# DeepFM on one core: a new order of VectorE's and ScalarE's work, and 384 embedding rows fetched one by one from SyncE's queue

**Profile.** One profiled execution on the slowest core, in us unless ns is written; L12 is line 12 of the kernel. 1 busy time (PEld: TensorE's weight loads), 2 busy tenths in 40 slices (PEclk: granted clock), 3 DMA queues, 4 the chain that ended last, 5 costly groups with the idle time before them and its releaser, 6 DMA issues.

```text
span 392.7 us, 5446 instructions
## 1 busy us (share of the span) xinstructions
PE 377.2 (96%) x1770; PEld 327.2 (83%) x1770; DVE 338.6 (86%) x354; ACT 246.2 (63%) x425; POOL 286.1 (73%) x308
## 2 busy tenths in 40 slices
PE   3999999999999999999999999999999998998994
PEld 2888888888888888888888888888888886767762
DVE  6699999989969797897969979698897899899953
ACT  5897865966538773576739656397565728551352
POOL 5777777777777777777777777777777777777750
PEclk9999999999999999999999999999999999999999
DMA  7833327333353225423263342733336222222220
GB/s 226 208 81 28 27 15 196 28 27 27 43 172 37 29 14 118 106 27 30 15 191 33 27 28 14 196 29 29 27 33 185 12 16 13 16 14 14 14 15 0
DMA packets 17157, 23.17 MB, mean 59 GB/s; under 512 B 6117, under 2 KB 16215, under 8 KB 16218
## 3 DMA queue, kind: packets, MB, share of 16 engines
q0 software_dynamic: 9536, 5.05, 22.8%
q1 hardware_dynamic: 7592, 17.76, 14.5%
HBM read 22.75 MB, written 0.04 MB: 58 GB/s over the span
## 4 chain that ended last, share of the span: by engine, by line
PE 83%; DVE 12%; issue 4%; ACT 1%; DMA 1%; DVEq 0%
PE cand L780 39%; PE cand L783 39%; DVE masked L398 2%; DVE pick_sums L439 1%; DVE pick_sums L453 1%; DVE picks L406 1%; DVE picks L458 1%; DVE gates L373 1%; DVE pick_sq L461 1%; PE cand L822 1%; DMA idx_raw<-sparse 1%; PE cand L829 1%; PE bank_b L800 1%; PE bank_b L822 1%; DVE last_picks L406 1%
## 5 line engine op out<-in xcount | busy, mean ns | idle before, releaser
L322 POOL DMA_INDIRECT rows<-table,row_idx x298 | 285.1, 957 | 93.5 <-issue 71.0
L780 PE MATMUL cand<-high,gates 128*128 128x462 f32 x826 | 313.5, 380 | 0.4 <-DVE gates L373 0.4
L783 PE MATMUL cand<-low,gates 128*128 128x462 f32 x826 | 309.5, 375 | 0.0
L780 PEld LDWEIGHTS cand<-high,gates 128*128 128x128 f32 x826 | 156.9, 190 | 22.1 <-issue 3.6
L783 PEld LDWEIGHTS cand<-low,gates 128*128 128x128 f32 x826 | 156.6, 190 | 20.2 <-issue 1.9
L406 DVE TENSOR_REDUCE picks<-masked 128x66 f32<-128x924 f32 x56 | 107.6, 1921 | 1.9
L398 DVE TENSOR_TENSOR masked<-cand,mask 128x924 f32<-128x924 f32 x58 | 64.8, 1118 | 30.6 <-PE cand L783 30.3
L628 ACT ACTIVATE gates<-distance,one 128x512 fp32r<-128x512 bf16 (+1 forms) x120 | 78.6, 702 | 0.0
L620 ACT ACTIVATE distance<-codes,minus_key 128x512 bf16<-128x512 f16 (+1 forms) x116 | 76.2, 705 | 0.1
L373 DVE TENSOR_SCALAR gates<-bank_a,key_of 128x512 fp32r<-128x512 f32 (+1 forms) x90 | 61.0, 730 | 1.9 <-ACT bank_a L614 1.9
L595 ACT CAST high<-stage 128x462 fp32r<-128x462 f32 (+2 forms) x52 | 31.0, 596 | 35.6 <-DMA stage<-tabs 35.5
(11 more groups left out here) (89 smaller groups left out, 98.6 us busy)
## 6 DMA issues: line engine op xcount, KB each, us to landing
stage<-tabs SPq DMA_DIRECT2D x7, 1617.0 KB
rows<-table,row_idx POOLq DMA_INDIRECT x298, 3.2
codes<-codes_dram SPq DMA_DIRECT2D x28, 128.0 KB
stage<-tabs SPq DMA_DIRECT2D x7, 231.0 KB, 4.5
idx_raw<-sparse SPq DMA_DIRECT2D x1, 208.0 KB, 2.5
w_sb<-w2t SPq DMA_DIRECT2D x1, 128.0 KB
dense_sb<-dense_cols SPq DMA_DIRECT2D x1, 120.0 KB
xT<-dense_rows SPq DMA_DIRECT2D x1, 112.0 KB
```

The source lines that it names most:

```text
L322: pool.indirect_dma_start(out=rows[t % RING][:, g * W:(g + 1) * W], out_offset=None, in_=table[:, :], in_offset=bass.IndirectOffsetOnAxis( ...
L780: first = nc.tensor.matmul(to, gate, high[f % 2][:, k, :], start=(k == 0), stop=False)
L783: last = nc.tensor.matmul(to, gate, low[f % 2][:, k, :], start=False, stop=(k == CHUNKS - 1))
```

**Starting point.**

| what | value |
|---|---|
| time, median of 3 | 395.13 us |
| time of the profiled execution, its span | 394.47 us, 392.7 us |
| busy: PE, VectorE, ScalarE, GpSimd | 96%, 86%, 63%, 73% of the span |
| granted TensorE clock | 9 of 9 in nearly all 40 slices |
| TensorE, 60 to 110 us | 239 matmuls begun, busy 50.00 of 50.00 us |
| TensorE, 310 to 340 us | 132 matmuls begun, busy 28.59 of 30.00 us |
| TensorE, 360 to 375 us | 70 matmuls begun, busy 13.37 of 15.00 us |
| VectorE, 310 to 340, 340 to 360, 360 to 375 us | busy 28.84, 19.18, 12.97 us |
| last matmul of the last job | begins at 383.3 us |
| gathers by GpSimd | 298, mean 957 ns each |

**Computes.**

```python
sp_emb = emb_tables[fidx, sp_input]              # 2048 x 26 x 32
lin_vals = lin_tables[fidx, sp_input, 0]         # 2048 x 26
lin_output = ds_input @ lin_w.T + lin_b + jnp.sum(lin_vals, axis=1, keepdims=True)
s = jnp.sum(sp_emb, axis=1)
bi_pooled = 0.5 * (s * s - jnp.sum(sp_emb * sp_emb, axis=1))
x = jnp.concatenate([bi_pooled, ds_input], axis=1)
h = jax.nn.relu(x @ w1.T + b1)
h = jax.nn.relu(h @ w2.T + b2)
out = jax.nn.sigmoid(h @ fw.T + fb + lin_output)
```

**Patch.**

- VectorE's gates: two of seven chunks in the last four jobs instead of three; ScalarE makes the fifth.
- VectorE's order: tile 11 is summed one turn earlier (turn 23), tile 12 stays in turn 26 but between the two picks, and tile 13, in turn 27, comes ahead of `add_lin`. The last chunk of a field's table is split ahead of the gates. The mask of blocks 1 to 3 is made in three instructions instead of one.
- `xT` loses its 32 zero rows (47 rows instead of 79), and with them the memset; scaling `w1` moves to turn 5.
- In the last but one job TensorE's four network steps stand one or two chunks earlier. ScalarE's `relu2` of two late groups stands ahead of work on the last tiles.
- The last field of tiles 3, 6 and 10 is no longer gathered by GpSimd: SyncE reads 20 indices at a time into registers and issues a DMA of one row (132 bytes) for each, in a turn behind a job's load of codes; 7 turns a tile, 384 rows in all. Three more small VectorE instructions clamp their indices at the start.

```diff
+    BY_ROW = [3, 6, 10]
+    PF = [GF[t] - (t in BY_ROW) for t in range(TILES)]
+    ROWS_AT = [5, 12, 20]
+    TURN_ROWS = 20
...
-    DVE_GATES = 3
-    ACT_GATES = CHUNKS - DVE_GATES
+    DVE_GATES = [3] * (NJ - 4) + [2] * 4
+    ACT_GATES = [CHUNKS - n for n in DVE_GATES]
...
-    TILE_AT = {2 * t + 2: t for t in range(TILES - 3)}
+    TILE_AT = {2 * t + 2: t for t in range(TILES - 5)}
+    TILE_AT[NJ - 7] = TILES - 5
+    TILE_IN = {NJ - 4: TILES - 4, NJ - 3: TILES - 3}
...
-    AT_A = {(2, 4): TURN, (3, 0): L1A, (3, 2): L1B, (3, 5): L2}
+    AT_A = {(2, 3): TURN, (2, 6): L1A, (3, 1): L1B, (3, 4): L2}
...
         @block.sync
...
+            def load_rows(n, p0):
+                t = BY_ROW[n]
+                if p0 == 0:
+                    sp.wait_ge(one_step, 3)
+                    if t >= RING:
+                        sp.wait_ge(reduced, 2 * (t - RING + 1))
+                p1 = min(p0 + TURN_ROWS, P)
+                _, at = nc.values_load_multi_w_load_instructions(
+                    one_idx[n:n + 1, p0:p1], engines=[mybir.EngineType.SP], min_val=0, max_val=F * CATS - 1,
+                    skip_runtime_bounds_check_because="one_idx is clamped")
+                for p in range(p0, p1):
+                    sp.dma_start(rows[t % RING][p:p + 1, PF[t] * W:GF[t] * W], table[bass.DynSlice(at[p - p0], 1), :]
+                                 ).then_inc(one_by_one[t % RING], 16)
+            turns = {ROWS_AT[n] + p0 // TURN_ROWS: (n, p0) for n in range(len(BY_ROW)) for p0 in range(0, P, TURN_ROWS)}
             for j in range(1, 4):
                 load_codes(j)
             for f in range(1, MMF):
                 sp.wait_ge(low_made, casts_until(f - 1, CHUNKS - 1))
                 sp.dma_start(stage[:, :], tabs[f, :, :]).then_inc(stage_in, 16)
                 for j in range(FIRST_OF[f - 1] + 4, min(FIRST_OF[f] + 4, NJ)):
-                    sp.wait_ge(distance_made, (j - 2) * ACT_GATES)
+                    sp.wait_ge(distance_made, ACT_UNTIL[j - 2])
                     sp.wait_ge(key_copied, j - 3)
                     load_codes(j)
+                    if j in turns:
+                        load_rows(*turns[j])
...
         @block.vector
...
             for j in range(NJ - 2):
                 pick(j, 0)
                 if j - 1 in SUMMED_OF:
                     b = SUMMED_OF.index(j - 1)
                     sum_pick_squares(b, 0, TB, MMF, b + 1)
-                make_gates(j + 2, 0, DVE_GATES)
-                if (j, 0) in CHUNK_AT:
+                if (j, 0) in CHUNK_AT and CHUNK_AT[j, 0][1] == CHUNKS - 1:
                     low_chunk(*CHUNK_AT[j, 0])
+                if j == NJ - 4:
+                    sum_tile(TILE_IN[j])
+                make_gates(j + 2, 0, DVE_GATES[j + 2])
+                if (j, 0) in CHUNK_AT and CHUNK_AT[j, 0][1] < CHUNKS - 1:
+                    low_chunk(*CHUNK_AT[j, 0])
+                if j == NJ - 3:
+                    sum_tile(TILE_IN[j])
                 if j in HIDDEN:
                     add_lin(HIDDEN[j])
-                if j == NJ - 3:
-                    sum_tile(B0 - 1)
                 pick(j, 1)
...
         @block.scalar
...
             square_sums(E_G)
+            relu2(A_G)
             act.wait_ge(gathered[LAST % RING], gathered_until(LAST) - 16 * (GF[LAST] - SPLIT))
             square_rows(LAST, LAST, 0, SPLIT)
-            relu2(A_G)
             relu1(E_G, 0)
             relu1(E_G, 1)
             sigmoid(A_G)
+            relu2(E_G)
             square_last(TB + 1, TB + 2)
-            relu2(E_G)
```

More of the change, by code:

```diff
@@ L5, with build_deep_fm @@
 from contextlib import ExitStack
-def build_deep_fm(nc, dense_rows, dense_cols, sparse, cols, table, tabs, w1x, w2t, b2c, fwc, linw, out):
+def build_deep_fm(nc, dense_rows, dense_cols, sparse, cols, singles, table, tabs, w1x, w2t, b2c, fwc, linw, out):
     fp32 = mybir.dt.float32
@@ L45, in build_deep_fm @@
     GMAX = max(GF)
+    BY_ROW = [3, 6, 10]
+    PF = [GF[t] - (t in BY_ROW) for t in range(TILES)]
+    ROWS_AT = [5, 12, 20]
+    TURN_ROWS = 20
     SQ, SUM, BOTH = slice(0, E), slice(E, 2 * E), slice(E, E + W)
     LIN = slice(2 * E, 2 * E + 1)
+    X_PAIRS, X_LIN, X_DENSE = slice(0, E), slice(E, W), slice(W, X)
     V = E + W
@@ L78, in build_deep_fm @@
     CANDS = 3
+    DVE_GATES = [3] * (NJ - 4) + [2] * 4
+    ACT_GATES = [CHUNKS - n for n in DVE_GATES]
+    DVE_UNTIL = [sum(DVE_GATES[:j]) for j in range(NJ + 1)]
+    ACT_UNTIL = [sum(ACT_GATES[:j]) for j in range(NJ + 1)]
     FIRST_OF = [min(j for j, (g, t) in enumerate(JOBS) if g == f) for f in range(MMF)]
@@ L93, in gathered_until, with rows_until @@
     def gathered_until(t):
-        return 16 * sum(GF[u] for u in range(t % RING, t + 1, RING))
+        return 16 * sum(PF[u] for u in range(t % RING, t + 1, RING))
+    def rows_until(t):
+        return 16 * P * sum(u in BY_ROW for u in range(t % RING, t + 1, RING))
     def codes_until(j):
@@ L116, in build_deep_fm @@
     LET = [0] + list(itertools.accumulate(LET_OF[j] for j in range(NJ) for _ in range(SIZE[j] * len(HALVES))))
-    assert 10 * AHEAD + LET[-1] > 10 * sum(GF)
+    assert 10 * AHEAD + LET[-1] > 10 * sum(PF)
     def begun_until(n):
@@ L146, in build_deep_fm @@
         sums = sb("sums", [P, 3, V])
+        one_raw = sb("one_raw", [len(BY_ROW), P], i32)
+        one_wrap = sb("one_wrap", [len(BY_ROW), P], i32)
+        one_idx = sb("one_idx", [len(BY_ROW), P], i32)
         col_raw = sb("col_raw", [R, P], i32)
@@ L152, in build_deep_fm @@
         codes = [sb(f"codes{k}", [P, N], fp16) for k in range(3)]
-        distance = sb("distance", [P, ACT_GATES, N], bf16)
+        distance = sb("distance", [P, max(ACT_GATES), N], bf16)
         gates = sb("gates", [P, SLOTS, N], f32r)
@@ L176, in build_deep_fm @@
         ident16 = sb("ident16", [P, P], fp16)
-        xT = sb("xT", [X, B])
+        x_and_y = sb("x_and_y", [2 * E + 1, B])
+        xT = x_and_y[0:X, :]
+        y = x_and_y[2 * E:2 * E + 1, 0:2 * N].rearrange("p (k n) -> p k n", k=2)
         w1_sb = sb("w1_sb", [X, H1])
@@ L188, in build_deep_fm @@
         sum_sq = sb("sum_sq", [2 * E, N])
-        y = sb("y", [1, 2, N])
         cand = [pb(f"cand{k}", [P, 2, N]) for k in range(CANDS)]
@@ L217, in build_deep_fm @@
         mask_made = sem("mask_made")
-        x_rest_made = sem("x_rest_made")
+        w1_scaled = sem("w1_scaled")
         high_made = sem("high_made")
@@ L239, in build_deep_fm @@
         gathered_end = sem("gathered_end")
+        one_in = sem("one_in")
+        one_step = sem("one_step")
+        one_by_one = [sem(f"one_by_one{k}") for k in range(RING)]
         squared = sem("squared")
@@ L265, in _ @@
             sp.dma_start(codes_dram, col_code[:, :]).then_inc(codes_out, 16)
-            sp.dma_start(xT[V:X, :], dense_rows).then_inc(weights_in, 16)
+            sp.dma_start(xT[X_DENSE, :], dense_rows).then_inc(weights_in, 16)
             sp.dma_start(w1_sb[:, :], w1x).then_inc(weights_in, 16)
@@ L272, in _ @@
             sp.dma_start(dense_sb[:, :, :].rearrange("p t d -> p (t d)"), dense_cols).then_inc(weights_in, 16)
+            sp.dma_start(one_raw[:, :], singles).then_inc(one_in, 16)
             sp.wait_ge(codes_out, 16)
@@ L287, in _ @@
                 for j in range(FIRST_OF[f - 1] + 4, min(FIRST_OF[f] + 4, NJ)):
-                    sp.wait_ge(distance_made, (j - 2) * ACT_GATES)
+                    sp.wait_ge(distance_made, ACT_UNTIL[j - 2])
                     sp.wait_ge(key_copied, j - 3)
                     load_codes(j)
+                    if j in turns:
+                        load_rows(*turns[j])
+            for j in range(NJ, max(turns) + 1):
+                load_rows(*turns[j])
             for m in range(len(GROUPS)):
@@ L315, in _ @@
                 pool.nop(nofuse=True)
-                for g in range(GF[t]):
-                    n = sum(GF[:t]) + g
+                for g in range(PF[t]):
+                    n = sum(PF[:t]) + g
                     if begun_until(n) > 0:
@@ L354, in find_subs, with make_mask @@
                                                ALU.add).then_inc(sub_step, 1)
-            def make_mask(b0, b1):
-                t = slice(b0 * TB, b1 * TB)
-                c = slice(b0 * TB * MMF, b1 * TB * MMF)
+            def make_mask(b):
+                t = slice(b * TB, (b + 1) * TB)
+                c = slice(b * TB * MMF, (b + 1) * TB * MMF)
                 nc.vector.tensor_tensor(mask[:, t, :, :].rearrange("p t f s -> p (t f) s"),
-                                        sub_of[:, c].unsqueeze(2).broadcast_to([P, (b1 - b0) * TB * MMF, J]),
-                                        sub_id[:, :].unsqueeze(1).broadcast_to([P, (b1 - b0) * TB * MMF, J]),
+                                        sub_of[:, c].unsqueeze(2).broadcast_to([P, TB * MMF, J]),
+                                        sub_id[:, :].unsqueeze(1).broadcast_to([P, TB * MMF, J]),
                                         ALU.is_equal).then_inc(mask_made, 1)
@@ L396, in pick @@
```

(80 more changed lines are left out.)

**Predicted.** TensorE was taken as the limit for most of the span, with only its late waits removable: 395.1 - 2.8 (two waits for VectorE) - 0.5 (relu2 at the end) = 391.8 us, range 389.8 to 394.8 us.

**Effect.** Run time stayed within half a per cent, down by 0.37%.

The changed kernel takes 393.36 us (median of 10 runs, 393.06 to 393.63) against 394.73 us for the kernel before in the same comparison (10 runs, 394.19 to 395.54): a ratio of 0.9963, 95% interval 0.9953 to 0.9973. It is faster by 1.4 us, where 3.3 us were forecast, and it lies inside the forecast range. The profiled execution took 393.02 us with a span of 391.2 us (before: 394.47 and 392.7 us).

The account below looks back on a forecast made before the run.

Parts of the forecast that it names:

- Two waits of TensorE, 1.4 us each: TensorE's last jobs, waiting for VectorE's xT and for its sums of squares: both go, 2.8 us.
- VectorE's pick that ran late: VectorE's pick at 356.19 us was to begin some 3 to 4 us earlier, as soon as TensorE ends its job.
- no idle time from 312 us up to that pick: VectorE falls behind from 312 us: tile 11's sum, three gates at 0.69 us, then no idle time until 356.19 us.
- one VectorE gate less in each of four turns: VectorE's late stretch: one gate taken from each of four turns, 2.4 us, the last of half width.
- ScalarE has room for one more gate a turn: ScalarE can take the gate moved from VectorE in each turn; no cost was counted.
- Nothing in the change shortens: TensorE for most of the span: a job of 56 matmuls takes 11.7 us, and the change does not shorten it.
- only its waits near the end can go: TensorE is the limit for most of the span; only its waits near the end can be saved.
- ScalarE's relu2 near the end no longer behind the last pick: Kernel's end: relu2 stops waiting behind the last pick, whose place in TensorE's wait was 1.8 us; 0.5 us counted.
- SyncE's row loads keep pace: SyncE's queue: 20 rows take 9.4 us, an estimated 11 us with the indices, just inside a job of 11.7 us.
- the fear: SyncE: 0.7 us a row, 14.4 us a turn, 38 us behind over 14 turns, some 20 beyond its lead; about 410 us.
- the three gathers fewer: GpSimd: three gathers fewer end no wait of the path, so no gain was counted.

**Why the prediction was right in its direction and wrong in its size.**

The main cause of the measured outcome: the new order of the tile sums takes about 2.9 us of waiting from TensorE near the end, and the cut of layer 1's input from 79 to 47 rows costs TensorE 1.9 us of that again. With the rows put back to 79 and all else as changed the kernel took 391.48 us, against 393.36 as changed and 394.73 before.

- **Two waits of TensorE, 1.4 us each, were to go (2.8 us).** Right. They are gone from the waits, and at the two places the lead over the kernel before grows by 1.3 and 1.6 us. VectorE's pick that ran late, at 356.19 us, begins at 352.89. One reading on the way was wrong: VectorE was said to have no idle time from 312 us up to that pick, and it waited 1.20 us for ScalarE at 340.51 us. So by the traces tile 11 made the first wait only; ahead of the second it was the sum of tile 12 (1.28 and 1.26 us from 344.53 us).
- **It was put down to tile 11, to tile 12 and to one VectorE gate less in each of four turns (2.4 us).** The tiles are right, the gates are not needed: with the third gate back on VectorE the kernel took 393.05 us, and the two waits stayed away. "ScalarE has room for one more gate a turn" failed by a little: with the fifth gate its `relu2` kept TensorE waiting 0.30 us ahead of one layer 3, and with four gates that wait is gone.
- **"Nothing in the change shortens" a job of TensorE, "only its waits near the end can go".** This is the step that failed: it asked what could get shorter, not what could get longer. The sum had no term for layer 1 over 47 rows instead of 79, as if cutting zero rows were free. Of the six layer 1 matmuls woven into the last full jobs, five take 0.38 to 0.40 us more with 47 rows than with 79 and all else as changed (1.68 us against 1.28 from the last chunk matmul ahead of it to the second behind), at 512 columns and at 256 alike, and one 0.14 us more: 2.1 us by these numbers, 1.9 us in the median times. It shows in none of TensorE's waits, since it counts as busy there; it shows only in the spacing of the matmuls, and in the weight load, which starts 0.31 to 0.33 us late and no longer ahead of its matmul. Padded with zeros to 65 rows the kernel took 391.51 us; padded to 64, the layer ran as with 47 (that kernel took 399.22 us, since its first codes came late). The Trainium skill, page "TensorEngine Tiling (Array Packing)", section "Key Properties", says that changing the tiling mode drains TensorE, and its section "Available Configurations" lists modes of 64 rows beside the full 128. The step between 64 and 65 rows and the gaps on both sides of the layer agree with that; no row names the mode, so that this is the reason is argued, not shown. The Trainium skill, page "TensorE: Matmul & The Clock Gate", section "Why this matters for your kernels", says that one matmul over 32 rows takes the same time as over 128. One by itself was not run here; in a stream of 128-row matmuls a layer over 47 rows cost 0.4 us more than one over 79.
- **ScalarE's relu2 near the end no longer behind the last pick, 0.5 us.** Nearly right at full clock, less in the changed kernel's profile. TensorE's wait for it fell from 2.3 to 0.9 us, but from the last pick's mask to the last sigmoid the kernel takes 7.4 us instead of 7.6. Part of it went to the clock: from 388.4 us to the end the granted clock was 0.50 in the changed kernel's profile, and 0.99 from 390 us before, and the last layer's pair of matmuls took 0.59 us instead of 0.38. With layer 1 back at 79 rows that pair took 0.38 us, and the stretch 7.2 us. In the other profiles of the new order, all with that pair at 0.58 to 0.59 us, the stretch took 7.4 to 8.1 us.
- **SyncE's row loads keep pace; the fear was 0.7 us a row and about 410 us.** The forecast held. A row took 0.42 us, a turn with its codes 10.5 us, and with all gathers back on GpSimd the kernel took 393.22 us. They also bring nothing, as was forecast of the three gathers fewer. The sum of that fear does not close: SyncE 38 us behind is 3 to 15 us more than a lead of two to three jobs of 11.7 us, not 20.

With the missing terms the sum comes close: 394.73 - 2.8 - 0.2 + 1.9 for the rows + 0.3 for ScalarE's gate = 393.9 us, against 393.36. The skeleton of the forecast stood on the waits alone, and waits don't show what an instruction itself will cost in another shape.

**What to carry to other kernels.**

A small matmul woven into a stream of full-height ones should keep the stream's form: here padding with zeros to 65 rows or 79 was free, and 47 and 64 rows cost 0.4 us each time. Ask of every changed shape on the engine that sets the time what it costs there, also where it does less arithmetic; look at the spacing of the instructions around it, not only at the waits. And where an engine runs late, moving one long sum out of its stretch can be worth more than taking small pieces from it: here the gates moved to ScalarE brought nothing once the tiles were in place.

**What the runs showed of the hardware that was not expected.**

- The step lies between 64 and 65 rows: layer 1's weight load starts 0.31 to 0.33 us late with 47 and with 64 rows, and without a gap with 65 and with 79, but for one of the six with either, which came 0.36 us late behind ScalarE's work on its bank.
- With the 47 rows alone in the kernel before, TensorE's granted clock fell to 0.50 for some 10 us after an idle time of 1.43 us and one such layer; that run took 400.81 us (all six 397.2 to 400.81). The same idle time with 79 rows, and 47 rows without the idle time, left it at 1.00. What it is in the two together was not settled.
- With layer 1 padded to 64 rows, where the load of the dense inputs has 31 rows of 8 KB, ScalarE waited 8.2 us for the first codes; padded to 65, with 32 rows of 8 KB, there was no such wait. From 10 to 15 us the DMA engines moved 64 GB/s in the one and 149 GB/s in the other. That the number of rows is the cause is only argued: the weights' load differs by a row as well.
- A DMA of a single row of 132 bytes with its address from a register took 0.42 us of SyncE's queue, no more than one of the seven static loads at the start (3.27 us for seven).
